# Storing 32 of 128 rows of each tile's node sums, with the other rows zeroed ahead of time

### What does this kernel compute?

```python
kj = k[src] + e                                     # e = edge_attr @ We
alpha = einsum('ehc,ehc->eh', q[dst], kj) / sqrt(C)
ea = exp(alpha - segment_max(alpha, dst)[dst])
msg = (v[src] + e) * ea[:, :, None]                 # divided by the sum of ea in the end
out = segment_sum(msg, dst)
```

### Which lines change?

The store of a group's sums is cut in two: the last 32 rows (FEW) of each tile are always stored, and the other 96 by a transfer with a condition, read for each group from a table many_i, which is 1 where a tile of the group has a node with a rank below 96. The prepare stage computes that table on VectorE, and ScalarE's queue writes the fill row `empty` (zeros, and -1e30 in the peak and name columns) over rows 0 to 95 of all tiles of part_d, 17 tiles in each of 48 steps and 16 at the end, and waits for all of it before the stage ends.

```diff
+FEW = 32
 # prepare
+    EACH = -(-TILES // NT)
 # prepare, ScalarE
+            def empty_parts(i, tiles):
+                eng.dma_start(rows_as_tiles(part_d)[0:P - FEW, bass.ds(i * EACH, tiles), :],
+                              empty[0:P - FEW].rearrange("p (o c) -> p o c", o=1).to_broadcast([P - FEW, tiles, ROW]))\
+                   .then_inc(parts_out, 16)
+
             def step(i, b, u):
                 if not isinstance(i, int) or i < NT - 1:
+                    empty_parts(i, EACH)
                     deviation(i + 1, 1 - b)
                     columns(i + 1, 1 - b)
...
             drive(eng, step)
+            empty_parts(NT - 1, TILES - (NT - 1) * EACH)
+            eng.wait_ge(parts_out, 16 * NT)
 # prepare, VectorE
+            last.then_inc(ranked, 1)
+            eng.wait_ge(ranked, 1)
+            eng.tensor_reduce(lowest, rank_f[:].rearrange("p (g t) -> p g t", t=G), AX, ALU.min).then_inc(ranked, 1)
+            eng.wait_ge(ranked, 2)
+            eng.tensor_scalar(many_i[:], lowest, float(P - FEW), None, ALU.is_lt)
 # edges_and_mix, SyncE
             def store(g, b):
                 hold(eng, u_sb, G * (g + 1), passed)
-                eng.dma_start(part_rows[:, bass.ds(g * G, G), :], part[b]).then_inc(part_out[b], 16)
+                eng.dma_start(part_rows[P - FEW:P, bass.ds(g * G, G), :], part[b][P - FEW:P]).then_inc(part_out[b], 16)
+                many = eng.value_load(many_i[0:1, bass.ds(g, 1)], min_val=0, max_val=1)
+                eng.dma_start(part_rows[0:P - FEW, bass.ds(g * G, G), :], part[b][0:P - FEW], cond=many)\
+                   .then_inc(part_out[b], 16)
```

More of the change, by code:

```diff
@@ L152, in build @@
         name_f = sb("name_f", [P, TILES])
+        many_i = sb("many_i", [P, NG], I32)
         state = sb("state", [P, KD, KVW])
@@ L157, in build @@
         arena = sb("arena", [P, ARENA])
-        stage(prepare, ident, eps, src_t, dst_t, (rank_f, first_f, name_f), state, node_f, last_i,
+        stage(prepare, ident, eps, src_t, dst_t, (rank_f, first_f, name_f, many_i), state, node_f, last_i,
                 Carve(arena, ARENA), x, dst, (src_cols, dst_cols, prev_cols),
@@ L162, in build @@
                 (L0_gnn_bk, L0_gnn_bv, L0_gnn_bq, L0_gnn_bs, L0_mix_bk, L0_mix_bv, L0_mix_ln2_b),
-                kv_d, q_d, xn_d, xs_d, extra_d)
-        stage(edges_and_mix, ident, eps, src_t, dst_t, (rank_f, first_f, name_f), state, Carve(arena, ARENA), wide,
+                kv_d, q_d, xn_d, xs_d, extra_d, part_d)
+        stage(edges_and_mix, ident, eps, src_t, dst_t, (rank_f, first_f, name_f, many_i), state, Carve(arena, ARENA), wide,
                       dst, edge_cols, L0_gnn_We,
@@ L174, in prepare @@
 def prepare(nc, sem, psum, ident, eps, src_t, dst_t, tables, state, node_f, last_i, carve, x, dst, cols, weights, biases,
-            kv_d, q_d, xn_d, xs_d, extra_d):
+            kv_d, q_d, xn_d, xs_d, extra_d, part_d):
     w6 = carve(6, KD, D)
@@ L203, in prepare @@
     at = [carve(1) for _ in range(2)]
-    tile_f, cnt, dist = carve(NT), carve(NT), carve(NT)
-    rank_f, first_f, name_f = tables
+    tile_f, cnt, dist, lowest = carve(NT), carve(NT), carve(NT), carve(NG)
+    ranked, parts_out = sem("ranked"), sem("parts_emptied")
+    EACH = -(-TILES // NT)
+    rank_f, first_f, name_f, many_i = tables
     passed = sem("pa_passed")
@@ L420, in _ @@
             for n in range(2):
-                eng.tensor_scalar(rank_f[:, n * HALF:(n + 1) * HALF], psum[4 + n][:, 0:HALF], -1.0, float(P - 1),
-                                  ALU.mult, ALU.add)
+                last = eng.tensor_scalar(rank_f[:, n * HALF:(n + 1) * HALF], psum[4 + n][:, 0:HALF], -1.0,
+                                         float(P - 1), ALU.mult, ALU.add)
+            last.then_inc(ranked, 1)
[3 more added lines that the diff above has]
+            eng.tensor_scalar(many_i[:], lowest, float(P - FEW), None, ALU.is_lt)
             eng.wait_ge(loaded, 13 * 16)
@@ L675, in _ @@
             for b in range(2):
-                eng.wait_ge(part_out[b], 16 * (NG // 2))
+                eng.wait_ge(part_out[b], 32 * (NG // 2))
         LOADS = 14 * 16
@@ L901, in sums_out @@
                 if h == 0 and seen(g, 2):
-                    eng.wait_ge(part_out[b], 16 * u)
+                    eng.wait_ge(part_out[b], 32 * u)
                 for t in range(h * HT, (h + 1) * HT):
```

### What does the profiler show before the change?

The page is one execution under the profiler, slowest core; times in us unless marked ns, Lnnn a source line. Parts: engine busy times, 40 slices in busy tenths (PEclk is TensorE's granted clock), DMA queues, the critical chain, the costliest instruction groups (busy, mean ns, idle before and its releaser), DMA issues. The chain is left out here.

```text
span 3767.6 us, 52077 instructions
## 1 busy us (share of the span) xinstructions
PE 2652.7 (70%) x12692; PEld 2115.5 (56%) x12693; DVE 2496.1 (66%) x5370; ACT 1279.3 (34%) x2908; POOL 2272.6 (60%) x2072
## 2 busy tenths in 40 slices
PE   6777567788787878788878788878751033099992
PEld 2333356666666666666666666666640023089992
DVE  5777567777777777777777777777754675134444
ACT  3444133343343334444443343334310011034441
POOL 1222477777777777777777777777751522723331
PEclk8999888899999999989998899999985555599996
DMA  6333677777788878788888788888761422522226
GB/s 182 109 109 109 204 218 244 241 247 245 243 254 250 259 243 250 245 246 255 260 254 250 245 249 251 259 249 253 241 196 30 149 66 70 164 74 72 70 71 221
DMA packets 391631, 738.91 MB, mean 196 GB/s; under 512 B 55215, under 2 KB 274011, under 8 KB 378156
## 3 DMA queue, kind: packets, MB, share of 16 engines
q1 hardware_dynamic: 249788, 353.91, 31.6%
q0 software_dynamic: 120928, 365.60, 30.1%
q10 hardware_dynamic: 20880, 19.01, 1.7%
HBM read 528.29 MB, written 211.02 MB: 196 GB/s over the span
## 5 line engine op out<-in xcount | busy, mean ns | idle before, releaser
L698 POOL DMA_INDIRECT arena<-kv_d,arena x832 | 937.6, 1127 | 254.4 <-issue 252.6
L700 POOL DMA_INDIRECT arena<-q_d,arena x832 | 928.6, 1116 | 253.6 <-issue 253.3
L777 PE MATMUL banks<-arena 128*128 128x256 f32 x3328 | 782.5, 383 | 30.6 <-DMA arena<-in_edge_cols 26.8
L777 PEld LDWEIGHTS banks<-arena 128*128 128x128 f32 x3328 | 624.4, 193 | 121.7 <-issue 16.3
L803 PE MATMUL banks<-arena 128*128 128x273 f32 x1664 | 522.6, 443 | 39.2 <-ACT arena L905 35.6
L803 PEld LDWEIGHTS banks<-arena 128*128 128x128 f32 x1664 | 305.9, 208 | 194.1 <-ACT arena L905 155.5
L905 ACT ACTIVATE arena<-banks 128x273 f32<-128x273 f32 x832 | 324.5, 400 | 188.9 <-PE banks L803 170.3
L1015 DVE TENSOR_TENSOR arena<-arena,banks 128x1024 f32<-128x1024 f32 x208 | 252.7, 1215 | 191.9 <-DMA arena<-q_d,arena 189.3
L361 PE MATMUL banks<-arena 128*128 128x512 f32 x588 | 270.6, 611 | 78.1 <-DVE arena L449 77.0
L790 PE MATMUL banks<-ident,arena 64*128 64x64 f32 x104 | 30.3, 291 | 394.4 <-ACT arena L896 394.4
L1499 POOL DMA_INDIRECT y_d<-arena x105 | 125.1, 1191 | 281.9 <-DVE arena L1810 207.7
(11 more groups left out here) (261 smaller groups left out, 4372.9 us busy)
## 6 DMA issues: line engine op xcount, KB each, us to landing
part_d<-arena SPq DMA_DIRECT2D x104, 1092.0 KB, 8.5
arena<-in_edge_cols SPq DMA_DIRECT2D x104, 1024.0 KB, 11.5
slot_d<-arena SPq DMA_DIRECT2D x105, 136.0 KB
arena<-slot_d SPq DMA_DIRECT2D x105, 136.0 KB, 2.1
arena<-kv_d,arena POOLq DMA_INDIRECT x832, 7.8
arena<-q_d,arena POOLq DMA_INDIRECT x832, 6.5
kv_d<-arena SPq DMA_DIRECT2D x49, 256.0 KB, 2.0
arena<-y_d SPq DMA_DIRECT2D x7, 1792.0 KB, 10.5
```

Source lines behind the costliest of these rows:

```text
L698: eng.indirect_dma_start(kv[b][:, t], None, kv_d, bass.IndirectOffsetOnAxis(src_c[b][:, t:t + 1].bitcast(I32), 0)).then_inc(done, 16)
L700: eng.indirect_dma_start(q[b][:, t], None, q_d, bass.IndirectOffsetOnAxis(dst_c[b][:, t:t + 1].bitcast(I32), 0)).then_inc(done, 16)
L777: mm = eng.matmul(E_ps[h][:, t * D:(t + 1) * D], ea[b][:, c, e:e + P], we[:, c], start=c == 0, stop=c == KD - 1)
```

### How fast was the old version?

| what | before |
|---|---|
| median of three runs | 3,759.39 us |
| profiled execution: its own time, span | 3,769.34 us, 3,767.6 us |
| prepare stage, about | 0 to 426 us |
| edge stage, about | 427 to 2,822 us |
| GpSimd gathers of kv_d (L698): count, busy, mean of one | 832, 937.6 us, 1,127 ns |
| GpSimd gathers of q_d (L700): count, busy, mean of one | 832, 928.6 us, 1,116 ns |
| gather of kv_d in 500 to 2,820 us: shortest, median, longest | 953, 960, 2,527 ns |
| moved by DMA in all | 738.91 MB |

### What happened to the run time?

Change in run time: +7.5%.

The changed kernel takes 4,041.17 us (median of four runs, 4,037.69 to 4,044.99) against 3,759.93 for the kernel before in the same session: a ratio of 1.0748, 95% interval 1.0732 to 1.0764, or 281 us slower. The two profiled executions are 273 us apart.

The account below looks back on a forecast made before the run. GpSimd's gathers and their issue were taken to bound the edge stage, leaving it about unchanged; 75 to 80 us added in the prepare stage gave 3,838 us, range 3,765 to 3,900.

Parts of the forecast that it names:

- Which side: Whole kernel: slower at chance 0.80, faster 0.14, within 0.2% 0.06.
- nothing to gain in the edge stage: Edge stage: GpSimd's gathers and their issue, 2,372 us, bound it; removing 87.2 MB of stores moves its end by about nothing.
- a shift of phase: Edge stage: VectorE's phase may shift when the stores go, put at 20 us either way.
- the long gathers: Edge stage: gathers of some 1.9 us instead of 0.96 start inside VectorE instructions on SBUF operands, not behind transfers.
- the fill takes 7.0 us of a step: Prepare stage: fill 7.0 us at 255 GB/s plus 2.6 us of transfers, 1.8 over the 7.8 us step, 88 us in 49.
- 2.1 us more of waiting for the gather: Prepare stage: VectorE's wait for looked-up nodes, mean 1.4 us, up to 3.5, grows 2.1 us each step, 103 us.
- the two overlap: Prepare stage: the fill's 88 us and the gather wait's 103 us overlap, leaving 75 to 80 us with the last fill's tail.
- The other side it named: Edge stage: transfers do delay long gathers; fewer stores give back 135 us against 80 lost, 3,705 us; faster had chance 0.14.

### Why was the prediction wrong?

**The main cause.** The change put a transfer of 1,740 KB, which lands 10.2 us after its issue, into every step of a stage whose steps took 7.8 us. A small gather that each step must wait for is issued 1.8 us behind it and lands only when the big one does, 7.9 us after its issue instead of 2.5. The wait of VectorE for that gather rose from 65.8 to 318.1 us, 252 of the 264 us by which the prepare stage grew; the whole kernel lost 281. With half the fill the wait was 156.6 us and the kernel took 3,879. Taking away this one wait does not give everything back. With the gather's result used one step later the changed kernel took 3,929 us instead of 4,041, and the same edit took the kernel without the fill only from 3,763 to 3,714; the prepare stages of these two were still 199 us apart. There VectorE waited instead for stores issued behind a fill, 119.8 us in a stretch of 300. So the cause, as far as these runs show it, is any transfer that a step waits for and that is issued behind the fill, and the gather is the one that ended last in the changed kernel.

**Which side.** The prediction said slower, by 78 us, 3,838 in a range of 3,765 to 3,900. The direction and the stage were right, the size was off by a factor of 3.6, and the measured time lies far outside the range.

**Right: nothing to gain in the edge stage.** It said that GpSimd's issue of gathers bounds that stage, so that 87 MB of stores could go without moving its end. The DMA share fell from 0.80 to about 0.66 and the edge gathers landed in 4.1 us instead of 8.1, yet the stage took 2,409 us against 2,403. With the full stores put back beside the fill it took 2,391; the 18 us are within the 20 that the prediction allowed for a shift of phase. In all three kernels the stage is the sum of the gathers' own time on GpSimd, 508 us of issue, and 27 to 28 us.

**Right as far as it goes: the long gathers.** The prediction held that a gather on GpSimd takes 1.9 us instead of 0.96 when it starts inside a VectorE instruction with both operands in SBUF, and not because transfers are in the way. The second half is borne out: the mean gather of keys and values took 1,127 ns before and 1,138 after, with the transfers much thinned. The first half rests on the timeline alone; no run tried it. The Trainium skill (SBUF — State Buffer, "SBUF: two separate sides") says that VectorE and GpSimd share one pair of SBUF ports as an exclusive lock, and that the loser blocks until the other is done. Two long gathers of the kernel before, started at 1,508.31 and 1,518.29 us, agree: they lasted 0.83 and 0.84 us beyond the end of the VectorE instruction they had started in, which is most of a gather's own 0.96.

**Mis-sized: the fill takes 7.0 us of a step.** The prediction added 7.0 us for the fill to 2.6 us of other transfers, 9.6 in a step of 7.8, and priced the stage by the 1.8 us over. As work of the DMA engines this was too much. The fill's queue took 46.6% of 16 engines over 300 us with 23 fills, 6.1 us a fill, and the other queues 19.7%, 2.6 us: 8.7 us a step of the changed kernel, 0.9 over the old step, or some 43 us in 49 steps. But a step took 13.0 us, so for 4.3 us of each the engines had nothing to do. As a duration 7.0 us was too little: the fill landed after 10.2 us. The rate of 255 GB/s was that of all transfers in the first 35 us; the old fill by itself, 6,688.5 KB in 34.4 us, ran at 199 GB/s, which gives 9.0 us for 1,740.4 KB. Nor do bytes alone set the duration. Filling 128 rows, a third more bytes, landed after 10.3 us in a kernel of about the same time (4,045 us), so leaving out 32 partitions saved nothing.

**The step that failed: 2.1 us more of waiting for the gather, and "the two overlap".** The prediction took the longest such wait before, 3.5 us, for what a full load of transfers does to it: 2.1 us more than the mean of 1.4, 103 us in 49 steps. It let this overlap with the 88 us of the fill and kept 75 to 80. Measured, the wait is 6.6 us in every step, 5.2 us more than before, as much as the step grew (from 7.8 to 13.0). Fill and wait do not overlap; they form a ring. In a step of the changed kernel, from 300 to 313 us, the fill is issued, 9.7 us later VectorE has the nodes, it works for 3.1 us, and the next fill is issued: 12.8 us, 13.0 in the mean. In the last 3.2 us of that step, from 309.6, the DMA share is 0.22. Half a fill shows the wait by itself. The engines were 0.61 busy, 6.0 us of a 9.7 us step, so their work cannot have set the step; the fill lasted 5.8 us, and the prepare stage still grew by 94 us, as much as VectorE's wait did (91). The Trainium skill (DMA: Bandwidth & Descriptors, "Issuing engines are not separate DMA queues") says that transfers from the ScalarE, SyncE and GpSimd queues run on the same 16 engines and interleave. The trace agrees with both: in that step the packets of SyncE's queue took 9.5% of the 16 engines in 303 to 306 us beside the fill's 90.6%, and the gather's packets ran from 306 to 309 us, among the last of the fill. It helped the gather little: the 64 KB landed 7.9 us after their issue, within a microsecond of the fill's end.

**Not a cause: TensorE's clock.** The granted clock fell from 0.97 to 0.76 in the prepare stage, and TensorE's matmuls on the node tiles there slowed from 611 to 795 ns in the mean. But in a step taken from the timeline they ended at 307.0 us, 2.6 us before VectorE's wait did: the clock fell in a stage where TensorE sat idle behind VectorE in each step.

**The other side it named**, that the thinned transfers would shorten the edge gathers and win 135 us, did not come: the gathers did not get shorter.

**Still open.** Why 96 partitions take as long as 128 is not shown. It is not that 96 partitions reach only 12 of the 16 engines: in 301.5 to 303.5 us the packets of the fill kept 98.8% of all 16 busy. It ends unevenly, with a DMA share of 1.02, 0.66 and 0.18 in the microseconds from 306, where the fill of 128 partitions kept 1.01 in the mean of 305 to 310 us. How much of the 199 us that stay when the gather's result is used a step later is waiting for stores and how much is engines at work (8.9 of 10.7 us a step) was not separated. Splitting the fill into smaller transfers was not tried.

### What carries over to other kernels?

A stage whose DMA engines are one third busy is not free room for a big transfer. Look first for the small transfer that each step waits for, and count what is issued behind the big one as landing when that one lands: its whole duration matters, and not its bytes over the mean rate. If such work must be put there, give the small transfer a step of slack first (here the result of the gather can be used one step later, worth 48 us even without the fill), and then the store that frees a buffer is the next to wait. And taking transfers out of a stage pays only where something on its critical engine waits for them.

### What did the runs show of the hardware that was not expected?

A transfer from 96 partitions took as long as one from 128 with the same 17 rows of 1,092 bytes from each: 10.2 against 10.3 us, for 1,740 and 2,320 KB, though the smaller one kept all 16 DMA engines busy too (98.8% in 301.5 to 303.5 us).

Transfers issued behind a large one, from other engines' queues, landed late. The look-up gather, issued 1.8 us behind the fill, landed with it, after 7.9 us instead of 2.5. The load of a 128 KB tile of x, issued within a microsecond of the fill, landed after 8.3 us instead of 2.1. With the fill at 921 KB these were 4.3 and 5.6 us. Beside the fill of 2,320 KB they were 8.0 and 6.2 us, so only the gather kept to the fill's end.
